# A recurrent scan on one core: the bias added by TensorE, sums read from PSUM, and VectorE's operations in another order

### What is the reference?

```python
B, L, D = (8, 1024, 256)
H, f, K = (2, 128, 16)

def _ln_fused_l2_bwd(x, target, g, b, eps=1e-06):
    Dh = x.shape[-1]
    mu = x.mean(-1, keepdims=True)
    var = ((x - mu) ** 2).mean(-1, keepdims=True)
    std = jnp.sqrt(var + eps)
    xh = (x - mu) / std
    gy = (g * xh + b - target) * g
    return (Dh * gy - gy.sum(-1, keepdims=True) - xh * (gy * xh).sum(-1, keepdims=True)) / (Dh * std)

def step(carry, inp):
    W1c, b1c = carry
    xq, xk, xv, et = inp
    Z1 = xk @ W1c + b1c
    grad = _ln_fused_l2_bwd(Z1, xv - xk, gw, gb)
    Attn = jnp.tril(xq @ jnp.swapaxes(xk, -1, -2))
    b1_bar = b1c - jnp.tril(et) @ grad
    Z1_bar = xq @ W1c - et * Attn @ grad + b1_bar
    last_eta = et[:, :, -1, :, None]
    W1n = W1c - jnp.swapaxes(last_eta * xk, -1, -2) @ grad
    b1n = b1c - (last_eta * grad).sum(-2, keepdims=True)
    return ((W1n, b1n), xq + _ln(Z1_bar, gw, gb))
```

### What does the change do?

The sum `z = k_ps + bs` is no longer made by VectorE. After a head's key products TensorE multiplies the identity by `bs` and accumulates the result in `k_ps`; the wait for the bias goes with it. The moments, the scaling and ScalarE's centring read `k_ps` in PSUM, and the tile `z` is gone. TensorE's wait before it overwrites `k_ps` is now on ScalarE's `zc` instead of on VectorE's sum. VectorE has nine counted operations for a head and step instead of ten. Its list is reordered: the two heads now alternate, `scaled` stands between `direction` and `gradient`, and each half-step ends with `gradient`, right behind which the other head's `error` and then the same head's `moments` follow.

```diff
-OPS = 10
+OPS = 9
...
                     if not early(u, 1):
-                        pe.wait_ge(d[h], u * OPS - OPS + 1)
+                        pe.wait_ge(zc_done[h], u)
...
                                 mm = pe.matmul(k_ps[h][32 * q:32 * q + 32, :],
                                                kqp[p % 2][:, h * 4 + q, half * 32:half * 32 + 32], ws[h][:, SQ * q + half],
-                                               start=(half == 0), stop=(early(u, 1) and half == SQ - 1))
+                                               start=(half == 0), stop=False)
+
+                        if not early(u, 2):
+                            pe.wait_ge(b_done[h], u - 1)
+                        mm = pe.matmul(k_ps[h][:], idf[:], bs[0 if early(u, 1) else 1 - p % 2][h][:],
+                                       start=False, stop=early(u, 1))
...
-                    act.activation(zc[h][:], z[h][:], ACT.Identity, bias=mv[h][:, 0:1], scale=-1.0
+                    act.activation(zc[h][:], k_ps[h][:], ACT.Identity, bias=mv[h][:, 0:1], scale=-1.0
...
-            def add_b(h, t, k, p):
+            def moments(h, t, k, p):
                 ve.wait_ge(z_mm[h], t + 1)
-                if not early(t, 2):
-                    ve.wait_ge(b_done[h], t - 1)
-                if not early(t, 1):
-                    ve.wait_ge(d[h], t * OPS)
-                ve.sem_inc(passed, 1)
-                ve.tensor_tensor(z[h][:], k_ps[h][:], bs[0 if early(t, 1) else 1 - p % 2][h][:], ALU.add).then_inc(d[h], 1)
-
-            def moments(h, t, k, p):
-                ve.wait_ge(d[h], t * OPS + 1)
-                ve.bn_stats(stats[h][:], z[h][:]).then_inc(d[h], 1)
+                ve.bn_stats(stats[h][:], k_ps[h][:]).then_inc(d[h], 1)
...
-                ve.scalar_tensor_tensor(out=g2[h][:], in0=z[h][:], scalar=mv[h][:, 0:1], in1=gain2[:, h],
+                ve.scalar_tensor_tensor(out=g2[h][:], in0=k_ps[h][:], scalar=mv[h][:, 0:1], in1=gain2[:, h],
...
-            pipelined(ve, NU, [(at(error, 1), 2), (at(add_b, 0), 1), (at(alignment, 1), 2), (at(moments, 0), 1),
-                               (at(factor, 1), 2), (at(gather, 0), 1), (at(variance, 0), 1), (at(direction, 1), 2),
-                               (at(gradient, 1), 2), (at(scaled, 0), 1),
-                               (at(error, 0), 1), (at(add_b, 1), 1), (at(alignment, 0), 1), (at(moments, 1), 1),
-                               (at(factor, 0), 1), (at(gather, 1), 1), (at(variance, 1), 1), (at(direction, 0), 1),
-                               (at(gradient, 0), 1), (at(scaled, 1), 1)], peel=1, lead=LEAD, unroll=RING)
+            pipelined(ve, NU, [(at(error, 1), 2), (at(moments, 0), 1), (at(alignment, 1), 2), (at(gather, 0), 1),
+                               (at(factor, 1), 2), (at(variance, 0), 1), (at(direction, 1), 2), (at(scaled, 0), 1),
+                               (at(gradient, 1), 2),
+                               (at(error, 0), 1), (at(moments, 1), 1), (at(alignment, 0), 1), (at(gather, 1), 1),
+                               (at(factor, 0), 1), (at(variance, 1), 1), (at(direction, 0), 1), (at(scaled, 1), 1),
+                               (at(gradient, 0), 1)], peel=1, lead=LEAD, unroll=RING)
```

More of the change, by code:

```diff
@@ L2089, in ttt_scan @@
     bs = [[st.sb(f"bs{i}{h}", [P, P]) for h in range(HC)] for i in range(2)]
-    z, zc, g2, gy, junk, gw, grad = ([st.sb(f"{s}{h}", [P, P]) for h in range(HC)]
-                                     for s in ("z", "zc", "g2", "gy", "junk", "gw", "grad"))
+    zc, g2, gy, junk, gw, grad = ([st.sb(f"{s}{h}", [P, P]) for h in range(HC)]
+                                     for s in ("zc", "g2", "gy", "junk", "gw", "grad"))
     stats = [st.sb(f"stats{h}", [P, 6]) for h in range(HC)]
@@ L2312, in fn @@
                         return
-                    act.wait_ge(d[h], t * OPS + 3)
-                    act.activation(zc[h][:], z[h][:], ACT.Identity, bias=mv[h][:, 0:1], scale=-1.0
+                    act.wait_ge(d[h], t * OPS + 4)
+                    act.activation(zc[h][:], k_ps[h][:], ACT.Identity, bias=mv[h][:, 0:1], scale=-1.0
                                    ).then_inc(zc_done[h], 1)
@@ L2345, in fn @@
                         return
-                    pool.wait_ge(d[h], t * OPS + 4)
+                    pool.wait_ge(d[h], t * OPS + 3)
                     pool.tensor_tensor(rstd[h][:], var[h][:], power[:], ALU.pow).then_inc(rstd_done[h], 1)
@@ L2359, in fn @@
                         return
-                    pool.wait_ge(d[h], t * OPS + 6)
+                    pool.wait_ge(d[h], t * OPS + 5)
                     pool.tensor_tensor(mean1[h][:], s1[h][:], share[:], ALU.mult).then_inc(mean_done[h], 1)
@@ L2397, in _, with gather @@
             ve.tensor_scalar(spread[:], spread[:], idx[:, TM - 1:TM], None, ALU.mult).then_inc(prep, 1)
-            def add_b(h, t, k, p):
+            def moments(h, t, k, p):
                 ve.wait_ge(z_mm[h], t + 1)
-                if not early(t, 2):
-                    ve.wait_ge(b_done[h], t - 1)
-                if not early(t, 1):
-                    ve.wait_ge(d[h], t * OPS)
-                ve.sem_inc(passed, 1)
-                ve.tensor_tensor(z[h][:], k_ps[h][:], bs[0 if early(t, 1) else 1 - p % 2][h][:], ALU.add).then_inc(d[h], 1)
-            def moments(h, t, k, p):
+                ve.bn_stats(stats[h][:], k_ps[h][:]).then_inc(d[h], 1)
+            def gather(h, t, k, p):
                 ve.wait_ge(d[h], t * OPS + 1)
-                ve.bn_stats(stats[h][:], z[h][:]).then_inc(d[h], 1)
-            def gather(h, t, k, p):
-                ve.wait_ge(d[h], t * OPS + 2)
                 ve.sem_inc(passed, 1)
@@ L2417, in variance @@
             def variance(h, t, k, p):
-                ve.wait_ge(d[h], t * OPS + 3)
+                ve.wait_ge(d[h], t * OPS + 2)
                 ve.tensor_scalar(var[h][:], mv[h][:, 1:2], TTT_EPS, None, ALU.add).then_inc(d[h], 1)
             def scaled(h, t, k, p):
-                ve.scalar_tensor_tensor(out=g2[h][:], in0=z[h][:], scalar=mv[h][:, 0:1], in1=gain2[:, h],
+                ve.scalar_tensor_tensor(out=g2[h][:], in0=k_ps[h][:], scalar=mv[h][:, 0:1], in1=gain2[:, h],
                                         op0=ALU.subtract, op1=ALU.mult).then_inc(d[h], 1)
@@ L2427, in error @@
                 ve.wait_ge(rec_in[p], k * 16 + 16)
-                ve.wait_ge(d[h], t * OPS + 5)
+                ve.wait_ge(d[h], t * OPS + 4)
                 ve.sem_inc(passed, 1)
@@ L2435, in alignment @@
                 ve.wait_ge(zc_done[h], t + 1)
-                ve.wait_ge(d[h], t * OPS + 6)
+                ve.wait_ge(d[h], t * OPS + 5)
                 ve.sem_inc(passed, 1)
@@ L2442, in factor @@
                 ve.wait_ge(rates_done[h], t * 2 + 1)
-                ve.wait_ge(d[h], t * OPS + 7)
+                ve.wait_ge(d[h], t * OPS + 6)
                 ve.tensor_tensor(q2[h][:], s2[h][:], rr[h][:], ALU.mult).then_inc(d[h], 1)
             def direction(h, t, k, p):
-                ve.wait_ge(d[h], t * OPS + 8)
+                ve.wait_ge(d[h], t * OPS + 7)
                 ve.scalar_tensor_tensor(out=gw[h][:], in0=zc[h][:], scalar=q2[h][:], in1=gy[h][:], op0=ALU.mult,
@@ L2455, in gradient @@
                     ve.wait_ge(w_mm[h], t)
-                ve.wait_ge(d[h], t * OPS + 9)
+                ve.wait_ge(d[h], t * OPS + 8)
                 ve.sem_inc(passed, 1)
```

### Where does the old version spend its time?

The page is one execution under the profiler, slowest core; times in us unless marked ns, Lnnn a source line. Parts: engine busy times, 40 slices in busy tenths (PEclk is TensorE's granted clock), DMA queues, the critical chain, the costliest instruction groups (busy, mean ns, idle before and its releaser), DMA issues. The chain is left out here.

```text
span 6019.5 us, 121901 instructions
## 1 busy us (share of the span) xinstructions
PE 5577.8 (93%) x34096; PEld 3159.2 (52%) x34096; DVE 3994.1 (66%) x9514; ACT 3170.0 (53%) x7351; POOL 1938.5 (32%) x2159
## 2 busy tenths in 40 slices
PE   8899999999987999999999899999999989888677
PEld 5222222222224666666555466666655557666466
DVE  7788888888845666666333466666545445588787
ACT  2277777777762666666111366666511122366566
POOL 2000000000004666666111266666512100166454
PEclk9799999999998999999999999999999999999888
DMA  6655666555536010001211100010221137755322
GB/s 214 138 76 75 78 81 81 78 77 75 74 50 205 26 31 28 30 30 32 81 52 45 41 28 31 29 31 28 63 67 56 59 122 229 237 163 166 109 92 81
DMA packets 510992, 495.20 MB, mean 82 GB/s; under 512 B 110784, under 2 KB 415264, under 8 KB 510880
## 3 DMA queue, kind: packets, MB, share of 16 engines
q1 hardware_dynamic: 510880, 493.87, 34.9%
HBM read 323.98 MB, written 168.39 MB: 82 GB/s over the span
## 5 line engine op out<-in xcount | busy, mean ns | idle before, releaser
L581 DVE TENSOR_REDUCE co_neg_max<-co_row_ps 128x1 f32<-128x1024 f32 x1024 | 1218.8, 1217 | 248.4 <-PE co_row_ps L466 246.4
L541 ACT ACTIVATE co_probs<-co_col_ps 128x512 f32<-128x512 f32 x2048 | 1117.6, 597 | 422.3 <-PE co_col_ps L483 395.9
L483 PE MATMUL co_col_ps<-co_q,co_k 99*128 99x512 bf16 x2048 | 707.1, 383 | 9.4 <-ACT co_probs L541 6.6
L1223 POOL TENSOR_TENSOR wa_probs<-wa_probs,wa_recip 128x512 f32<-128x512 f32 x512 | 522.1, 1041 | 459.5 <-DVE wa_recip L1269 459.5
L466 PE MATMUL co_row_ps<-co_k,co_q 96*128 96x512 bf16 x2048 | 633.1, 391 | 13.2 <-DVE co_idb L575 6.3
L1257 DVE CUSTOM_DVE_ANT_0 wa_sim<-wa_s_ps,wa_mask 128x256 f32<-128x256 f32 x1024 | 375.6, 414 | 397.0 <-PE wa_s_ps L1088 363.2
L1149 ACT ACTIVATE wa_probs<-wa_sim,wa_low 128x256 f32<-128x256 f32 x1024 | 510.3, 500 | 194.9 <-DVE wa_low L1257 194.9
L494 PE MATMUL co_o_ps<-co_probs,co_v 128*32 128x512 f32 x4096 | 546.4, 605 | 58.1 <-DVE co_o_sb L606 54.7
L483 PEld LDWEIGHTS co_col_ps<-co_q,co_k 99*128 99x128 bf16 x2048 | 195.4, 96 | 657.5 <-ACT co_probs L541 430.5
L565 POOL COPY co_v<-co_dense 128x512 f32<-128x512 f32 x32 | 19.8, 620 | 1488.0 <-DMA co_dense<-values 1488.0
L1659 DVE SCALAR_TENSOR_TENSOR gf_hg<-gf_a_ps,gf_bias,gf_ge 128x512 f32<-128x512 f32 x160 | 119.7, 748 | 568.3 <-PE gf_a_ps L1512 568.3
(11 more groups left out here) (239 smaller groups left out, 10100.5 us busy)
## 6 DMA issues: line engine op xcount, KB each, us to landing
co_q<-qk_parts SPq DMA_DIRECT2D x384, 128.0 KB, 9.2
co_k<-qk_parts SPq DMA_DIRECT2D x384, 128.0 KB, 12.2
ts_rc<-rec SPq DMA_DIRECT2D x63, 641.0 KB, 4.2
qk_parts<-pj_split SPq DMA_DIRECT2D x48, 512.0 KB, 4.2
rec<-tp_recs SPq DMA_DIRECT2D x16, 1028.0 KB, 5.5
wa_xr<-x SPq DMA_DIRECT2D x128, 128.0 KB, 2.0
x<-wa_out SPq DMA_DIRECT2D x128, 128.0 KB, 1.9
gf_x<-x SPq DMA_DIRECT2D x64, 256.0 KB, 3.3
```

What stands on the lines that cost most here:

```text
L483: pe.matmul(col_ps[pos % 3][:], k2[p][0:K2, h, kt * P:(kt + 1) * P], q2[p][0:K2, h, qc * CH:(qc + 1) * CH], start=True, stop=True).then_in ...
L541: act.activation(probs[m % 4][:, h], col_ps[place(m, h) % 3][:], ACT.Exp, scale=float(EA) ** -0.5).then_inc(col_read, 1)
L581: ve.tensor_reduce(neg_max[p][:, u:u + 1], row_ps[u % 2][:].rearrange("r a n -> r (a n)"), AXX, ALU.max, negate=True).then_inc(maxed, 1)
L1223: pool.tensor_tensor(part, part, recip[:, 2 * g:2 * g + 2].rearrange("r (h e) -> r h e", e=1).to_broadcast([P, 2, 2 * WIN]), ALU.mult).the ...
```

### How long did it take before?

| quantity | before |
|---|---|
| median of three runs | 6013.17 us |
| the profiled execution | 6021.3 us |
| its span in the profile | 6019.5 us |
| mean granted TensorE clock of that execution | 0.965 |
| scan, first and last sum (L2406) start at | 5232.4 and 5639.2 us |
| 5300 to 5600 us, in the scan: TensorE busy | 242.55 us |
| the same 300 us: VectorE busy | 253.23 us |
| the same 300 us: ScalarE busy | 202.47 us |
| the same 300 us: GpSimd busy | 196.85 us |
| the same 300 us: granted TensorE clock | 1.00 |

### Faster or slower?

The edit hardly moved the run time (-0.17%).

The changed kernel takes 5998.38 us, the median of 13 runs, and the kernel before on the same chip takes 6009.58 us, also of 13. The ratio is 0.9983, with a 95% interval from 0.9975 to 0.9991, which is 5 to 15 us of gain. The single runs of either kernel spread over 15 to 18 us, so the profiled execution of the kernel after (span 5987.9 us against 6019.5 us) lies far to the good side. Stages that the change doesn't touch make up much of that: the first moments start at 5223.2 us there, where the first sum of the kernel before starts at 5232.4 us. The scan has therefore to be read by itself.

A forecast was written before the change was run, and what follows sets the result against it. VectorE was taken to bound the scan at 3.21 us a half-step; 0.69 us saved, less 0.3 to 0.4 us waiting for TensorE and perhaps 0.1 us for the direction, left about 0.2 us, 25 us in all: 5988 us (5972 to 6004).

The forecast's parts named there:

- faster by over 0.2%: Whole program: the outcome given chance 0.8, against 0.15 for within 0.2% and 0.05 for slower by over 0.2%.
- the term for TensorE: TensorE in each scan half-step: one more product, at most 0.39 us busy, fits into 0.61 us idle at 3.0 us.
- VectorE as the pace before the change: Scan before the change: VectorE sets the pace, 93 sums in 300 us, a half-step of 3.21 us.
- The gaps of 0.2 us before the gradient and the error: VectorE's list in the scan: idle about 0.2 us before each of the two operations; the new order fills both.
- The wait for the gradient's way through TensorE: Scan, from gradient to the same head's moments: the moments should wait 0.3 to 0.4 us for TensorE.
- VectorE's new half-step: Scan after the change: 2.52 us without the loop through TensorE; about 0.2 us saved from 3.21 us with it.
- The direction, put 0.1 us closer to its factor: VectorE's direction in the new order: stands closer to its factor, which costs perhaps 0.1 us of a half-step.
- Reading PSUM in place of a tile in SBUF costs nearly nothing: VectorE's reads of `k_ps`: nearly no added cost, since the sum already read PSUM in 0.29 us.
- The strongest way to the other side: Identity product stretches the gradient's way through TensorE to 1.3 us or more; gain lost, about 6020 us; no own chance.

### Why the prediction missed part of the gain

The prediction was 5988 us (5972 to 6004), a gain of 25 us; the kernel took 5998.38 us against 6009.58 us, a gain of 11 us (5 to 15). The time is inside the range and the direction was right, but "faster by over 0.2%", which had been given 8 chances in 10, is not what came out: the gain is 0.17%, with 0.2% inside its interval (0.09% to 0.25%).

**The main cause of the outcome: the gain of VectorE was taken back by TensorE, whose one added product costs 0.56 us of every half-step.** With that product and its wait left out, so that no sum had the bias, the program took 5932.23 us, 66 us less than the changed kernel, and a half-step of the scan fell from 3.086 to 2.602 us. With the product and its wait only moved, beside others of its kind, it took 5955.11 us.

**The step that failed** is the term for TensorE. The forecast gave the added product at most 0.39 us, its busy time by a like product of the kernel before, set it against 0.61 us in which TensorE idled in each half-step, and found that it fits at a half-step of 3.0 us. The like product was one that stands behind another full product; the first full product behind products with 32 output rows was busy for 0.49 us in the same trace, and the added one stands as that one does. It runs as 128x128, between eight products with 32 output rows and eight more. Its own start to the next is 0.41 us, the eight ahead of it stretch from 0.46 to 0.58 us, and the eight behind it from 0.55 to 0.58 us. TensorE's half-step grows from 2.53 us of work (by the starts in the kernel without the product) to 3.09 us, and above 3.0 us it sets the pace. In the trace after the change it is busy for 300.00 of 300 us. Doubled in place, the product cost 0.22 us more (3.302 us a half-step, one run), so a bare product is 0.22 us and 0.34 us are the two changes of form. The move beside full products confirms it: it took 0.34 us off the half-step (3.086 to 2.748 us). The Trainium skill has a rule on this, in TensorEngine Tiling (Array Packing), Key Properties: "Changing tiling mode (not just tile) drains the TensorE"; the trace agrees in that each change costs time, 0.12 us on the products ahead and 0.19 us (0.41 - 0.22) behind.

**VectorE as the pace before the change: right.** The gaps of 0.2 us before the gradient and the error were idle time that counted. (They were not the only ones besides 0.03 us before the sum, as the forecast had it: 0.06 us more stood before two of the small operations on the moments.) The kernel before with two entries of VectorE's list swapped, and nothing else, took 5992.41 us (ratio 0.9972, 0.9961 to 0.9983), as much as the whole change brought. Its half-step fell from 3.203 to 3.057 us; the alignment, an operation of VectorE, was shorter there too (426 ns instead of 554), so the two gaps are not all of it.

**The wait for the gradient's way through TensorE, put at 0.3 to 0.4 us: right in mechanism and too large for this kernel.** It was the limit that the forecast set on VectorE's gain. With the order alone changed, VectorE's sum waited 0.30 us for TensorE; in the changed kernel without the added product the moments waited 0.15 us. The 0.85 us that they wait in the changed kernel are another thing: the gradient lies ready for 0.85 us while TensorE finishes other work.

**VectorE's new half-step, put at 3.0 us: too large.** Without the added product it ran at 2.602 us, and as TensorE was busy for 249.20 of 250 us even there, that is an upper bound. The direction, put 0.1 us closer to its factor, idles 0.5 us in 97, nothing. And the alignment, 554 ns in the kernel before, takes 300 ns in the changed one and 362 ns without the product. The forecast took the 554 ns for the operation's own time. Two errors of opposite sign met: VectorE could do better than forecast by at least 0.4 us, and TensorE worse by 0.1 us than its 3.0 us, and the slower engine decides. That the forecast's 3.0 us came near the measured 3.086 us is thus in part luck: it was derived from a wait of VectorE in the gradient's loop, and the time is set by TensorE's work.

**Reading PSUM in place of a tile in SBUF costs nearly nothing: right.** The moments take 299 ns instead of 283, the scaling 344 instead of 346, ScalarE's centring 404 instead of 433 ns.

**The strongest way to the other side**, that the identity product delays the gradient's product and the scan gets slightly longer, named the right mechanism. The way from a gradient to the moments became 1.72 us (of 1.08 us), but it ate about four fifths of what the change reached without the product, 0.48 of 0.60 us, and not all of it.

### What carries over to other kernels?

When work moves to an engine that idles, price it by the spacing of starts around the place where it goes, not by the busy time of a like instruction elsewhere: here a product of 0.22 us cost 0.56 us between products of another form, and moving it beside its own kind gave 43 us at no cost, which makes the change worth 53 us instead of 11. Then write down the period of both engines in the loop; the new period is the larger one. TensorE had 2.53 us of work in a half-step of 3.20 us, by the starts, and of these 0.67 us the added 0.56 us leave 0.11 us to gain. And before a larger change, try its cheapest part alone: swapping two entries of a list was worth as much as the whole change as it stood.

### What did the runs show of the hardware?

How long VectorE's alignment takes depends on GpSimd. It has two inputs in SBUF, as GpSimd's additions have. The first fence is the timeline of the kernel before, the second that of the kernel with the identity product moved:

```profile
5424.10 0.46 POOL L2378 TENSOR_TENSOR ts_bs<-ts_oq,ts_bs 128x128 f32<-128x128 f32 x1
...
5424.17 0.54 DVE L2438 CUSTOM_DVE_ANT_0 ts_junk<-ts_gy,ts_zc 128x128 f32<-128x128 f32 x1
```
```profile
5425.32 0.46 POOL L2388 TENSOR_TENSOR ts_out<-ts_oq,ts_bs 128x128 f32<-128x128 f32 x1
5425.44 0.49 DVE L2436 CUSTOM_DVE_ANT_0 ts_junk<-ts_gy,ts_zc 128x128 f32<-128x128 f32 x1
...
5428.23 0.29 DVE L2436 CUSTOM_DVE_ANT_0 ts_junk<-ts_gy,ts_zc 128x128 f32<-128x128 f32 x1
5428.24 0.60 POOL L2388 TENSOR_TENSOR ts_out<-ts_oq,ts_bs 128x128 f32<-128x128 f32 x1
```

The one that starts second takes longer: 0.49 instead of 0.29 us where GpSimd is first, and GpSimd's addition 0.60 instead of 0.46 us where VectorE is. In the kernel before, one of GpSimd's additions was running at the start of each of the 75 alignments between 5300 and 5540 us, and their mean was 554 ns. In the changed kernel that was so at 18 of 78; these took 358 ns, and the other 60, which met no addition, 284 ns. The Trainium skill states it in SBUF — State Buffer, Who interferes with whom: a VectorE instruction with two SBUF inputs contends with a GpSimd instruction that reads SBUF. The trace agrees in both directions. No run moved GpSimd's work by itself, so what this was worth in the scan before is argued from the timelines and not shown by an experiment.
